# The down projection of a mixture-of-experts stage as three fp32r products in place of one fp32 product

### Which function is being tuned?

```python
router_logits = x @ router_w.T
routing_weights = softmax(router_logits, axis=-1)
top_k_weights, top_k_index = top_k(routing_weights, 2)
w_full = sum(one_hot(top_k_index, 8) * top_k_weights[..., None], axis=1)

def expert_step(acc, ew):
    gw, uw, dw, w = ew
    hid = silu(x @ gw.T) * (x @ uw.T)              # 512 wide
    return (acc + w[:, None] * (hid @ dw.T), None) # back to 128
x = layernorm(x + sum over the experts)
```

### What does the change do?

The down weights get a rounded and a remaining part in `w_all` too (VectorE subtracts, once for each expert), and so does the turned hid: ScalarE writes the rounded part `hTh`, VectorE the remaining part `hTl`. The down projection of a tile becomes twelve fp32r matmuls of 128 columns (rounded x rounded, rounded x remaining, remaining x rounded, in four chunks each) that add up in one bank of PSUM. The bank of the turned hid is free again only when VectorE has made `hTl`.

```diff
-        w_all = sb("w_all", [P, 5, NE * F], F32R)
-        wg, wu, wd = (w_all[:, 0, :], w_all[:, 1, :]), (w_all[:, 2, :], w_all[:, 3, :]), w_all[:, 4, :].bitcast(F32)
+        w_all = sb("w_all", [P, 6, NE * F], F32R)
+        wg, wu, wd = [(w_all[:, 2 * k, :], w_all[:, 2 * k + 1, :]) for k in range(3)]
...
-        hT = [sb(f"hT{q}", [P, F]) for q in range(2)]
+        hTh = [sb(f"hTh{q}", [P, F], F32R) for q in range(2)]
+        hTl = [sb(f"hTl{q}", [P, F], F32R) for q in range(2)]
...
             def turn_hid(i, q, turn):
                 pe.wait_ge(m_hid, i + 1)
-                wait(pe, m_hT, i)
+                wait(pe, m_hT, 2 * i)
...
             def down(i, q, turn):
                 last_two = isinstance(i, int) and i >= NTILE - 2
-                mine = w_all[:, 4:5, bass.ds(cols[q if last_two else (q + 2) % DEPTH - 2], F)].bitcast(F32)
-                pe.wait_ge(m_hT, i + 1)
+                mine = w_all[:, 4:6, bass.ds(cols[q if last_two else (q + 2) % DEPTH - 2], F)]
+                pe.wait_ge(m_hT, 2 * i + 1)
                 wait(pe, m_y, i)
-                for c in range(FC):
-                    last = pe.matmul(bank[4][:, 0:D], hT[q % 2][:, c * P:(c + 1) * P], mine[:, 0, c * P:(c + 1) * P],
-                                     start=(c == 0), stop=(c == FC - 1))
+                for z_, (hh, part) in enumerate(((hTh, 0), (hTh, 1), (hTl, 0))):
+                    if z_ == 2:
+                        pe.wait_ge(m_hT, 2 * i + 2)
+                    for c in range(FC):
+                        last = pe.matmul(bank[4][:, 0:D], hh[q % 2][:, c * P:(c + 1) * P], mine[:, part, c * P:(c + 1) * P],
+                                         start=(z_ == 0 and c == 0), stop=(z_ == 2 and c == FC - 1))
                 last.then_inc(m_o, 1)
...
-                    for k, dst in enumerate((wg[0], wu[0], wd)):
+                    for k, dst in enumerate((wg[0], wu[0], wd[0])):
                         act.wait_ge(wn_tr, e * 3 + k + 1)
-                        nc.scalar.activation(dst[:, e * F:(e + 1) * F], turned[e % 2][k][:, :], ACT.Copy).then_inc(wn_hi if k < 2 else wn_taken[2], 1)
+                        nc.scalar.activation(dst[:, e * F:(e + 1) * F], turned[e % 2][k][:, :], ACT.Copy).then_inc(wn_hi, 1)
...
-                nc.scalar.activation(hT[q % 2][:, :], bank[3][:, :], ACT.Copy).then_inc(m_hT, 1)
+                nc.scalar.activation(hTh[q % 2][:, :], bank[3][:, :], ACT.Copy).then_inc(m_hT, 1)
...
-                    for k, dst in enumerate((wg, wu)):
-                        dve.wait_ge(wn_hi, e * 2 + k + 1)
+                    for k, dst in enumerate((wg, wu, wd)):
+                        dve.wait_ge(wn_hi, e * 3 + k + 1)
                         nc.vector.tensor_tensor(dst[1][:, e * F:(e + 1) * F], turned[e % 2][k][:, :],
                                                 dst[0][:, e * F:(e + 1) * F].bitcast(F32), ALU.subtract).then_inc(wn_taken[k], 1)
...
+            def lo_hid(i, q, turn):
+                dve.wait_ge(m_hT, 2 * i + 1)
+                nc.vector.tensor_tensor(hTl[q % 2][:, :], bank[3][:, :], hTh[q % 2][:, :].bitcast(F32), ALU.subtract).then_inc(m_hT, 1)
...
-            tiles(dve, (lo_tile, 1), (mul_up, 0), (scale_out, -2))
+            tiles(dve, (lo_tile, 1), (mul_up, 0), (lo_hid, -1), (scale_out, -2))
```

### Where does the old version spend its time?

How to read it: one execution, slowest core, us unless ns; L and a number is a source line. 1 busy time by engine, 2 the same in 40 slices (tenths; PEclk the granted TensorE clock), 3 DMA queues, 4 the chain that set the end, 5 groups by cost and what they waited for, 6 DMA issues and landing times.

```text
span 950.7 us, 20615 instructions
## 1 busy us (share of the span) xinstructions
PE 860.2 (90%) x6302; PEld 628.0 (66%) x6366; DVE 490.3 (52%) x1723; ACT 403.3 (42%) x957; POOL 265.0 (28%) x436
## 2 busy tenths in 40 slices
PE   6999999993999999999999999997769999999960
PEld 6888888872455555555555565554658888888850
DVE  5455556553234555555565555543744444444436
ACT  2444444440234444343444434433455555555525
POOL 8234333330000221111222222122403333333333
PEclk9999999995599999999999999986779999999985
DMA  5000000006344434333443444400731111111126
GB/s 153 4 12 11 0 1 0 0 11 151 62 84 83 96 72 91 81 84 81 87 89 79 93 94 94 84 13 12 228 69 44 45 45 45 42 42 45 45 61 227
DMA packets 92542, 63.10 MB, mean 66 GB/s; under 512 B 8267, under 2 KB 85974, under 8 KB 92502
## 3 DMA queue, kind: packets, MB, share of 16 engines
q1 hardware_dynamic: 86422, 51.24, 24.0%
q0 software_dynamic: 4352, 8.99, 3.1%
q10 hardware_dynamic: 1728, 2.36, 0.7%
HBM read 39.87 MB, written 20.53 MB: 64 GB/s over the span
## 4 chain that ended last, share of the span: by engine, by line
PE 87%; DMA 3%; DVE 3%; issue 3%; ACT 2%; SPq 2%; ACTq 0%; POOL 0%; DVEq 0%; POOLq 0%
PE bank L996 11%; PE bank L842 8%; PE bank L841 8%; PE bank L1012 7%; PE bank L732 5%; PE bank L852 5%; PE bank L870 4%; PE bank L817 4%; PE bank L1003 4%; PE bank L864 4%; PE bank L837 3%; PE bank L713 3%; PE bank L814 3%; PE bank L698 2%; PE bank L757 2%
## 5 line engine op out<-in xcount | busy, mean ns | idle before, releaser
L1386 DVE TENSOR_REDUCE mx<-bank 128x4 f32<-128x512 f32 x128 | 87.9, 687 | 145.6 <-PE bank L817 145.6
L1134 ACT ACTIVATE pT<-bank 128x512 f32<-128x512 f32 x128 | 76.3, 596 | 127.0 <-PE bank L842 127.0
L841 PE MATMUL bank<-stack 72*128 72x128 bf16 x512 | 118.0, 230 | 1.8 <-issue 0.7
L842 PE MATMUL bank<-nm_T,sel_max 48*128 48x128 bf16 x512 | 117.5, 229 | 0.0
L996 PE MATMUL bank<-w_all,xeh 128*128 x288 | 109.2, 420 | 0.0
L329 POOL TENSOR_TENSOR spare_pool<-minus_half 1x1 f32<-1x1 f32 x88 | 16.1, 183 | 285.4 <-DVE slot_i L1461 162.1
L842 PEld LDWEIGHTS bank<-nm_T,sel_max 48*128 48x128 bf16 x512 | 47.6, 93 | 62.1 <-issue 35.7
L640 POOL DMA_INDIRECT parts<-y_out,part_i x72 | 70.7, 983 | 31.8 <-issue 30.5
L1012 PE MATMUL bank<-w_all,hT 128*128 x576 | 76.3, 275 | 0.9 <-DVE y_out L1558 0.9
L1012 PEld LDWEIGHTS bank<-w_all,hT 128*128 128x128 f32 x576 | 70.0, 192 | 1.3 <-issue 1.3
L618 POOL DMA_INDIRECT slots<-row,slot_i x64 | 62.9, 982 | 19.0 <-issue 18.7
(11 more groups left out here) (253 smaller groups left out, 1874.9 us busy)
## 6 DMA issues: line engine op xcount, KB each, us to landing
stack<-scr SPq DMA_DIRECT2D x96, 192.0 KB
scr<-qk_part SPq DMA_DIRECT2D x48, 128.0 KB, 2.3
xs_in<-slots SPq DMA_DIRECT2D x72, 65.0 KB, 1.8
y_in<-parts SPq DMA_DIRECT2D x16, 256.0 KB, 5.6
x_nat<-in_x_dram SPq DMA_DIRECT2D x8, 256.0 KB, 4.4
a_in<-x_nat SPq DMA_DIRECT2D x16, 128.0 KB, 7.2
a_in<-in_ctx_dram SPq DMA_DIRECT2D x16, 128.0 KB, 6.5
scr<-qk_part SPq DMA_DIRECT2D x32, 64.0 KB, 2.1
```

The source lines that it names most:

```text
L841: pe.matmul(o, stack[p][1][:, h, j * S:(j + 1) * S], stack[p][0][:, h, j * S:(j + 1) * S], start=False, stop=False)
L842: last = pe.matmul(o, sel_max[:, h, :], nm_T[j][:, :], start=False, stop=(q == HG - 1))
L1134: nc.scalar.activation(pT[j][:, g, :], bank[4 + g % 2][:, :], ACT.Exp, scale=HD ** -0.5).then_inc(p_r, 1)
L1386: nc.vector.tensor_reduce(mx[j][:, HG * g:HG * g + HG], bank[2 + g % 2][:, :].rearrange("p (h k) -> p h k", h=HG), AX_X, ALU.max).then_inc ...
```

### What were the times without the change?

| | |
|---|---|
| time, median of 3 runs (lowest to highest) | 955.9 us (953.43 to 959.96) |
| profiled execution, its time | 952.43 us |
| profiled execution, its span | 950.7 us |
| TensorE matmul (PE), busy | 860.2 us, 90% of the span |
| TensorE weight load (PEld, overlaps PE) | 628.0 us, 66% |
| VectorE (DVE), ScalarE (ACT), GpSimd (POOL) | 490.3, 403.3, 265.0 us |
| mean granted TensorE clock in the span | 0.931 of full speed |

### What was predicted before the run?

TensorE was taken to set the pace in the loop over 72 expert tiles. 955.9 us plus 34 (32 for the products, 2 for preparing the down weights) gave 990 us, range 962 to 1022.

### Did it help?

Run time went up by 3.9%.

| | before | after |
|---|---|---|
| time, median (lowest to highest), 4 runs each | 954.75 us (953.43 to 959.96) | 993.5 us (988.82 to 994.96) |
| span of the profiled execution | 950.7 us | 992.4 us |
| TensorE matmul busy | 860.2 us, 6302 records | 898.9 us, 6590 records |
| VectorE busy | 490.3 us | 544.1 us |
| first turn of weights for the experts | 665.7 us | 670.3 us |

The ratio is 1.0387, 95% interval 1.0333 to 1.044: the kernel became 38.7 us slower by the medians. The spans differ by 41.7 us, of which 4.6 arose ahead of all code that the change touches; there the granted clock dipped to 0.94 between 360 and 480 us in this execution, and to 0.96 and 0.90 in other stretches of the one before. The profiles of the experiments reach the first turn of weights anywhere from 664.5 to 674.8 us, so these few microseconds are scatter of the clock.

What follows compares the result with a forecast made beforehand.

Steps and rivals of the forecast that it cites:

- the step that failed: Expert loop: TensorE works without a gap in one tile, so the extra 0.45 us per tile is all on TensorE.
- the 0.113 us of an fp32 weight load: Down projection: weight loads may be the limit, so each fp32r product costs 0.113 us and twelve cost 1.36 us.
- The strongest way to the other side: Down projection: single-part loads take half the time, twelve run at 0.06 us each, 0.18 us a tile won, 945 us.
- The slow rival: Down projection: 128 columns too few for the fast form, 0.225 us per product, 130 us more, 1086 us; about one in six.
- Per tile: Down projection: twelve products cost 1.36 us in place of 0.90, 0.45 us more per tile, 32 us over 72 tiles.
- VectorE's pass: Expert loop: one more 128x512 pass, like 687 ns, fits VectorE's idle time and ends before the next turn of hid.
- Preparing the weights: Down weights: eight more VectorE passes, mostly hidden, adding 2 us.

### Why was the prediction right in size, and the step that failed?

**The cause.** The kernel became 38.7 us slower (ratio 1.0387) because twelve fp32r products of 128 columns on TensorE, which sets the pace of the expert loop, replaced four fp32 products that show as eight records; each product, like each record, costs 0.11 us. Of the 36 us that the loop lost, 30 are the longer work of every tile (72 times 0.42 us) and 5 are lost around the branch of the loop, where TensorE's queue of instructions came too late. With only the four fp32 products put back, and the rest of the change kept, the ratio was 1.0037, 3.5 us.

**What paces a product.** The prediction took a product at the 0.113 us of an fp32 weight load, not at the 0.06 us that its columns would give. This held: twelve take 1.37 us. It was the load and not the columns: with 64 columns in each product the twelve still took 1.34 us, while with nine of the twelve loads halved in width (and with them the rows of their output) and 128 columns kept they took 0.91 us. The strongest way to the other side, loads at half of the price and 945 us, needed what the trace of before already spoke against: loads of fp32 weights start 0.113 us apart there with a single column, and a load for fp32r lasts the same 0.19 us as one of them. (The prediction called those loads four fp32 products; they are the four loads of two, which leaves its 0.113 us as it is.) The slow rival, a whole fp32 product's price of 0.225 us for each narrow fp32r product and 1086 us, is refuted by the same 1.37 us. The Trainium skill, "TensorE: Matmul & The Clock Gate", section "LDWEIGHTS (loading the stationary operand)", puts a load at its columns divided by 1.2, in ns, which is 107 ns for 128 columns and 53 for 64; these runs come near it, at 0.11 us and at 0.06. The Trainium skill, "FP8 and Floating Point Precision", section "TensorE Precision Notes", says that true FP32 makes four passes through the array; no run here parts these passes from the two loads that each fp32 product shows.

**Per tile.** Predicted were 0.45 us more for each tile. An undisturbed tile goes from 2.83 to 3.25 us, 0.42. The products alone add 0.47; some 0.08 comes back at the seam, since the down projection now starts 0.35 us after the turn of hid starts (782.78 to 783.13), where it was 0.43 (781.50 to 781.93).

**The step that failed.** The prediction let the whole loss of the loop come from the matmuls, judged by one tile in which TensorE works without a gap, and put at nothing the instructions that the change adds to TensorE's own queue. Every fourth tile is not like that one: the loop branches, TensorE reads the experts of the next tiles, and already before the change it stood idle there for 0.51 us. For each tile the queue now works out eight addresses for the down projection in place of four and tests for the added waits. From the turn of the input, which opens a tile, to the branch of the loop it is 2.1 us in place of 1.5; that is 0.6 more, where an undisturbed tile grew by 0.42. So the tile that ends with the branch lost 0.10 us more than the others. In the tile behind it the first product of gate and up came 0.22 us after the turn of the input, where it is 0.05 in an undisturbed tile and was 0.09 behind the branch before; and the twelve products took 1.46 us in place of 1.37, as their addresses were still being worked out while they ran. That tile lost 0.19 us more: together 0.29 us in four tiles, 5 us in the kernel. This is read from the traces; that it is the queue and nothing else was not tried by a run that has twelve products without its added instructions.

**VectorE's pass.** The prediction held that the added pass fits into VectorE's idle time and ends before the next turn of hid. In the kernel after, both were so: the pass ended at least 1.3 us ahead of that turn, and the scaled output, which VectorE makes behind the pass and for which TensorE's queue waits, started 0.37 us after the turn of the input, as before the change. But this holds only beside the longer products. With the four fp32 products put back and the pass kept, the scaled output started at 0.61 us, and four tiles took 12.52 us, against 12.12 before the change, 7 us in the whole loop. With the pass then cut to 8 of 512 columns it was 0.36 us, and four tiles took 12.28; with one of the two added waits dropped in its place, four tiles took 12.39.

**Preparing the weights.** Predicted were 2 us. From the first turn of weights to the first product of gate and up the kernel took 34.0 us before and 35.5 after; the six altered kernels, which have the same added passes over the weights, took 34.0 to 34.8. So it is at most 1.5 us, and too small to part from scatter.

**The sum.** 34 us were predicted, 32 for the products and 2 for the weights. The loop gave 36, about 30 in undisturbed pace (72 x 0.42) and 5 around the branch; the weights gave at most 1.5. That 990 us came so near to 993.5 is in part luck: 2 us too much for the products and some for the weights stand against the 5 us of the queue that the sum left out.

### What carries over to other kernels?

Count weight loads before columns: with 128 columns, three fp32r products cost three loads where one fp32 product costs two, so the split loses. No run here shows at how many columns it would win. Where two products share the loaded operand, put the other operands side by side: eight products of 256 columns ran at 963.8 us where twelve of 128 ran at 993.5 (the last addition of the two halves was left out there), though still not below the kernel before, at a ratio of 1.0079. Count also the addresses and waits that a change adds to the engine's own queue, and look at the tile in which the loop branches, not at a typical one. A pass on an idle engine is free only while what stands behind it on that engine is not late: the same pass cost nothing beside twelve products, and put the scaled output 0.24 us later beside four.

### What did the runs show of the hardware?

An fp32r product whose weights are 128x128 has a floor of 0.11 us, at 64 as at 128 columns, and 256 columns took 0.12 us in the first stage and 0.13 in the expert loop. With weights of 128x64 the floor fell to 0.06 us. The instructions that work out an address took 46 ns each in TensorE's queue and started about 0.12 us apart (eight between 785.4 and 786.2 us), and 1.2 to 1.3 us lay between the branch of the loop and the next turn of the input where the queue was late. So TensorE's queue became a limit of its own: with the narrow loads it waited 0.7 us for issue at the branch of the loop, so 0.47 us saved in an ordinary tile (3.25 to 2.78) shrank to (14.11 - 13.40) / 4 = 0.18 us on average.
